# Ternary weights in four VectorE passes instead of five, their last sum by TensorE; the first repetition's rotary sine products and sums on VectorE instead of GpSimd

## The chip, the cores and the metric

The kernel runs on one core of one Trainium2 chip. The metric is the device time of one execution in microseconds (us). A core has five engines with their own instruction streams: TensorE (PE in the profile, its weight loads PEld), VectorE (DVE), ScalarE (ACT), GpSimd (POOL) and SyncE (SP, which issues transfers). Each works through its stream in order, and semaphores tie the streams together.

## The reference, cut to what matters

The input is four sequences of 512 rows by 256. Two layers follow one another; each adds `s * silu(g)` to its input, where `s` is an attention and `g` a feed-forward network, both of the normalised rows.

```python
xn = _layernorm(x)
s = _L0_attn_ref(xn, wq, wk, wv, wo)      # 16 query heads, 4 key heads, rotary, windowed mask
g = _silu(_L0_ffn_ref(xn, w_gate_up, w_proj))
x = x + s * g
xn = _layernorm(x)
x = x + _L1_attn_ref(xn, ...) * _silu(_L1_ffn_ref(xn, ...))
```

The change touches two places of the first layer. The rotary embedding makes `xr*c - xi*s` and `xr*s + xi*c` of each query and key head. The feed-forward weights are made ternary, once, in groups of 64:

```python
w = w_fp32.astype(bfloat16); w_g = w.reshape(-1, 64)
scale = clip(mean(abs(w_g)), 1e-08)
q = clip(round(w_g / scale), -1, 1)
w_hat = (q * scale).reshape(w.shape)
return w + (w_hat - w)
```

## The kernel before, in words

The outer loop runs over four sequences, the repetitions (`b`). In each, the first layer's attention goes through 16 **units** (`s`): four key heads times four blocks of 128 rows. The order on every engine is written out by hand. In unit `s`:

- TensorE makes the scores (`scores0`, L964), projects up to two heads ahead for the rotary embedding (`rope_job`, L929), does up to two of the sixteen feed-forward jobs (`ffn_job`, gate or up, L1026), turns the probabilities of the unit before (`turn_probs0`, L975) and multiplies those of two units before by the values (`attend0`, L989).
- VectorE masks the scores and takes row maxima (`mask_and_max`, L1435, four pairs of instructions), multiplies the projected heads by the cosine (`times_cos`, L1416), and gates the feed-forward rows (`gate` L1446, `times_up` L1453). At units 5, 9, 13 and after the last it turns and scales the outputs of a key head (`outputs0`, L1461 to L1472).
- ScalarE copies four blocks of windowed keys when a key head begins (`key_windows`), takes the exponentials (`exps`, L764), swaps the halves of the projected heads (`swap`, L745 and L747), takes the tanh for a gate (L780) and copies the turned probabilities (L770).
- GpSimd multiplies the swapped heads by the sine (L601), adds them to the cosine product (L605), and sums squares of the feed-forward rows (`squares`, L611 to L618).

Only the first repetition also makes the ternary weights, in six pieces of 128 x 1024. ScalarE's `prepare(n)` makes a bf16 copy, its absolute value and its sign (L692 to L695). VectorE's `scales(n)` (L1318 to L1322) sums the groups and makes the scale and a threshold; `quantise(n, k)` compares with the threshold (k = 0, L1331), multiplies by the sign (L1333), by the scale (L1335), subtracts the weight (L1337) and adds the weight again (L1339). `TERN_STEPS` says how many of these steps a unit takes, `PREPARED` in which unit a piece is prepared. In the units of `TURN_UNITS` TensorE turns two whole pieces (`turn_weights`, L902), and ScalarE copies them into `wguT` and `wpT` (`turned_weights`, L711). Late in the first repetition the second layer's weights are split into bf16 parts (`split_ffn1`; ScalarE L723, VectorE L1348).

Results of TensorE for these jobs go to banks that are handed round: three of them in turn for the rotary, feed-forward and turning jobs. `misc_take` makes TensorE wait until the job that had the bank before is released: a rotary job by its swap, a gate by `gate`, an up by `times_up`, a turning by ScalarE's copy. The order of the jobs (`misc_jobs`) thus decides which bank a job gets.

Of the kernel before, what the change touches and what calls it, by code (L numbers as in the profile page):

```python
# [7 lines left out]
BF16 = mybir.dt.bfloat16  # L8
# [57 lines left out]
def misc_jobs(b):  # L66

    jobs = []
    for s in range(NKV * TT):
        jobs += [("rope", r) for r in rope_at(s)] + ffn_at(b, s) + ([("ot", 0)] if s == OT_UNIT else [])  # L70
        if b == 0 and s in TURN_UNITS:
            jobs += [("wt", 2 * TURN_UNITS.index(s) + k) for k in range(2)]
# [45 lines left out]
FFN_FIRST = [0, 0, 0, 2, 1, 1, 2, 2, 2, 1, 1, 1, 1, 2, 0, 0]  # L118
PREPARED = {1: 2, 3: 3, 6: 4, 8: 5}
TERN_STEPS = (2, 2, 2, 2, 2, 3, 3, 2, 2, 2, 3, 3, 2, 0, 0, 0)  # L120


def ternary_at(s):

    first = sum(TERN_STEPS[:s])
    return [(1 + k // 6, k % 6) for k in range(first, first + TERN_STEPS[s])]


SPLIT_AT = {13: ((0, 0),), 14: ((0, 1), (1, 0)), 15: ((1, 1),)}
TURN_UNITS = (2, 7, 12)  # L130
# [18 lines left out]
def build(nc, A, out):  # L149
    ctx = ExitStack()  # L150
    with ctx:
# [67 lines left out]
        def cut(at, *dims):  # L219
# [45 lines left out]
        tern_w, tern_a, tern_s = (  # L265
            [w1_flat[:, (3 * k + n) * PIECE:(3 * k + n + 1) * PIECE] for k in range(2)] for n in range(3))
        tern_q = w0_flat
        small = H[:, HC - 1, :]
        tsum = [small[:, 0 + 40 * i:0 + 40 * i + PG] for i in range(NPIECE)]
        tthr = [small[:, 16 + 40 * i:16 + 40 * i + PG] for i in range(NPIECE)]  # L270
# [111 lines left out]
        wt_freed = sig("wt_freed", 6)  # L382
# [52 lines left out]

        TURNS = [0, 2, 1, 3, 4, 5]
# [155 lines left out]
        def _(pool):  # L592
# [54 lines left out]
            for b in range(B):  # L647
# [8 lines left out]
                for s in range(NKV * TT):  # L656
# [3 lines left out]
                    for r in rope_at(s):  # L660
                        rotate(b, r)
# [12 lines left out]
        def _(act):  # L674
# [12 lines left out]
            def prepare(n):  # L687
# [4 lines left out]
                nc.scalar.activation(tern_w[k], tern_raw[i], ACT.Copy).then_inc(tern_act, 1)  # L692
                act.wait_ge(tern_act, 3 * n + 1)
                nc.scalar.activation(tern_a[k], tern_w[k], ACT.Abs).then_inc(tern_act, 1)
                nc.scalar.activation(tern_s[k], tern_w[k], ACT.Sign).then_inc(tern_act, 1)  # L695
# [3 lines left out]
            def turned_weights(k):  # L699

                n = TURNS[k]
                misc_wait(act, 0, ("wt", k))
                src = misc(0, ("wt", k))[:, :].bitcast(BF16)
                if n < NGU:
                    dst = wguT[:, :, n * 512:(n + 1) * 512]
                    src = src.rearrange("p (c n) -> p c n", c=DC)
                else:
                    j = 2 * (n - NGU)
                    dst = wpT[:, 2 * j:2 * j + 4, :]
# [95 lines left out]
            for b in range(B):  # L805
# [5 lines left out]
                for s in range(NKV * TT + 1):  # L811
# [13 lines left out]
                    for k in range(2) if b == 0 and s in TURN_UNITS else ():  # L825
                        turned_weights(2 * TURN_UNITS.index(s) + k)
# [4 lines left out]
                    for n, k in SPLIT_AT.get(s, ()) if b == 0 else ():  # L831
                        split_ffn1(n, k)
# [55 lines left out]
        def _(pe):  # L888
            pe.wait_ge(ident_loaded, 16)

            def turn_weights(k):

                n = TURNS[k]
                pe.wait_ge(tern_ready, 2 * (k // 2) + 2)
                misc_take(pe, 0, ("wt", k))
                dst = misc(0, ("wt", k))[:, :].bitcast(BF16)
                for j in range(8):
                    if n < NGU:
                        at_ = (n * 4 + j % 4) * DIM + (j // 4) * P
                    else:  # L900
                        at_ = 2 * HID * DIM // P + (j % 2) * HID + (4 * (n - NGU) + j // 2) * P
                    mm = nc.tensor.transpose(dst[:, j * P:(j + 1) * P], tern_q[:, at_:at_ + P], identb[:, :])  # L902
                misc_done(mm, ("wt", k))
# [116 lines left out]
            for b in range(B):  # L1020
# [13 lines left out]
                def projected(t, first=0, last=HC):  # L1034
                    if b == 0 and t == 0:
                        pe.wait_ge(wt_freed.sem, wt_freed.at(0, 6))
# [699 lines left out]
```

## Time and profile before

| what | value |
|---|---|
| median of 3 runs (lowest to highest) | 830.34 us (828.94 to 831.46) |
| the profiled execution, its own time | 829.26 us |
| its span from first to last instruction | 827.5 us |
| busy share of the span: PE, DVE, ACT, POOL | 94%, 74%, 57%, 36% |
| mean granted TensorE clock | 0.979 of full speed |

Times inside the trace count from the span's start. The profiled execution's own time is 1.8 us longer than its span. A matmul's busy time overlaps its neighbours', so a busy PE is not an engine at its peak.

### The profile page before, as it was taken

Reading aid. Unit: us, or ns where it says so; the run is one execution under the profiler, and the core shown is the slowest. Engines: PE = TensorE matmul, PEld = TensorE weight load, DVE = VectorE, ACT = ScalarE, POOL = GpSimd, SP = SyncE. Lnnn points to the kernel's source line nnn. Section 1 sums busy time; section 2 is a strip of 40 time slices with the busy share of each in tenths; the row PEclk is TensorE's granted clock in tenths of the full one; section 3 lists DMA queues with packets and bytes.
Section 4 is the critical chain, followed back from the end, with each engine's and each line's share of the span. In section 5 each row is a group of like instructions: output and inputs, shape, how many; then the busy total and the mean of one; then the engine's idle time right before and its main releaser. Section 6 shows DMA issues by size and latency. Waiting matters only on the chain.

```text
span 827.5 us, 13259 instructions
## 1 busy us (share of the span) xinstructions
PE 774.2 (94%) x4608; PEld 478.4 (58%) x4608; DVE 613.6 (74%) x1644; ACT 474.1 (57%) x962; POOL 295.0 (36%) x255
## 2 busy tenths in 40 slices
PE   4877968989999999999999999999999999999996
PEld 2554656836436667856446667865545667774533
DVE  6969786778857677787957677787976667778862
ACT  3796755253786766133795765243686766233483
POOL 1258651032006886001104887101102988200201
PEclk9989889999999999999999999999999999999998
DMA  9131002076003120039001310028101310007400
GB/s 301 54 91 45 1 27 82 1 202 181 3 2 97 46 59 8 1 109 242 9 2 46 84 59 20 1 78 252 30 2 32 85 33 1 2 36 231 91 3 26
DMA packets 56819, 55.37 MB, mean 67 GB/s; under 512 B 14257, under 2 KB 43313, under 8 KB 56753
## 3 DMA queue, kind: packets, MB, share of 16 engines
q1 hardware_dynamic: 52768, 49.63, 21.0%
q10 hardware_dynamic: 3664, 3.84, 1.7%
q0 software_dynamic: 320, 1.05, 0.4%
q8 instruction: 37, 0.61, 0.3%
q14 instruction: 30, 0.24, 0.1%
HBM read 39.00 MB, written 15.24 MB: 66 GB/s over the span
## 4 chain that ended last, share of the span: by engine, by line
PE 69%; DVE 11%; issue 11%; ACT 5%; POOL 2%; DMA 1%; ACTq 0%; POOLq 0%; DVEq 0%
PE bank L929 13%; PE bank L1040 6%; PE bank L1247 5%; PE bank L1231 5%; PE bank L964 5%; PE bank L1142 5%; PE bank L1026 5%; PE bank L1170 4%; PE bank L1214 3%; PE bank L1007 3%; PE bank L975 2%; PE bank L1219 2%; PE bank L1162 2%; PE bank L989 2%; ACT region L764 1%
## 5 line engine op out<-in xcount | busy, mean ns | idle before, releaser
L1605 DVE TENSOR_REDUCE mx<-bank 128x1 f32<-128x512 f32 x256 | 161.2, 686 | 27.6 <-PE bank L1170 22.7
L605 POOL TENSOR_TENSOR region<-region 128x512 f32<-128x512 f32 x75 | 99.9, 1332 | 148.1 <-DVE region L1423 143.4
L929 PE MATMUL bank<-xnT,wrope 128*128 128x512 f32 x320 | 147.4, 603 | 2.6 <-ACT xnT L734 1.6
L879 ACT ACTIVATE region<-bank 128x512 f32<-128x512 f32 x256 | 132.9, 602 | 25.7 <-PE bank L1219 24.2
L764 ACT ACTIVATE region<-region,nb 128x128 f32<-128x128 f32 x256 | 81.5, 390 | 69.3 <-DVE nb L1435 69.2
L929 PEld LDWEIGHTS bank<-xnT,wrope 128*128 128x128 f32 x320 | 58.7, 194 | 64.9 <-issue 60.3
L601 POOL TENSOR_TENSOR region<-region,sin_sb 128x512 f32<-128x512 f32 x60 | 79.8, 1330 | 42.6 <-ACT region L747 42.0
L634 POOL TENSOR_TENSOR region<-region,bo_bc 128x256 f32<-128x256 f32 x16 | 11.6, 728 | 204.0 <-DVE region L1484 204.0
L1416 DVE TENSOR_TENSOR region<-bank,cos_sb 128x512 f32<-128x512 f32 x80 | 54.3, 686 | 34.1 <-PE bank L929 33.8
L964 PE MATMUL bank<-region 128*128 128x128 f32 x512 | 76.1, 295 | 3.3 <-POOL region L605 1.7
L745 ACT ACTIVATE region<-bank 64x512 f32<-64x512 f32 x80 | 47.5, 594 | 49.0 <-DVE region L1416 39.6
L964 PEld LDWEIGHTS bank<-region 128*128 128x128 f32 x512 | 65.6, 200 | 16.0 <-issue 11.1
L1231 PE MATMUL bank<-region,V 128*17 128x512 f32 x512 | 67.4, 598 | 0.7 <-ACT region L879 0.7
L1214 PE MATMUL bank<-Qp,Kp 64*128 64x512 f32 x256 | 61.4, 430 | 0.4
L1040 PE MATMUL bank<-wpT,H 128*128 128x256 f32 x256 | 58.6, 382 | 0.0
L1441 DVE COPY region<-bank 128x512 f32<-128x512 f32 x48 | 33.0, 687 | 30.5 <-PE bank L975 30.5
L1461 DVE STREAM_TRANSPOSE o_turned<-bank 128x512 f32<-128x512 f32 x32 | 22.7, 710 | 44.1 <-PE bank L1231 42.5
L1026 PE MATMUL bank<-xnT_hi,wguT 128*128 128x512 f32 x128 | 49.6, 469 | 5.3 <-DVE th L1446 2.2
L1435 DVE CUSTOM_DVE_ANT_0 region<-bank,mask_rest 128x128 f32<-128x128 f32 x192 | 44.0, 284 | 10.4 <-PE bank L964 10.3
L1040 PEld LDWEIGHTS bank<-wpT,H 128*128 128x128 f32 x256 | 47.7, 190 | 6.8 <-issue 0.8
L1170 PE MATMUL bank<-Kp,Qp 64*128 64x512 f32 x192 | 50.3, 477 | 0.2
L1142 PE MATMUL bank<-region,w0T 128*128 128x512 f16 x192 | 46.9, 388 | 2.3 <-ACT H L854 2.3
(144 smaller groups left out, 1341.0 us busy)
## 6 DMA issues: line engine op xcount, KB each, us to landing
wrope<-in_wrope SPq DMA_DIRECT2D x80, 128.0 KB, 2.2
scratch<-region SPq DMA_DIRECT2D x16, 512.0 KB, 5.0
Qp<-scratch SPq DMA_DIRECT2D x56, 128.0 KB, 3.6
Kp<-scratch SPq DMA_DIRECT2D x56, 128.0 KB, 3.7
scratch<-region SPq DMA_DIRECT2D x16, 256.0 KB, 5.8
X<-in_x SPq DMA_DIRECT2D x4, 512.0 KB, 4.1
out<-X SPq DMA_DIRECT2D x16, 128.0 KB, 1.9
VW<-v_rows SPq DMA_DIRECT2D x16, 102.0 KB, 2.7
```

Source lines behind the costliest of these rows:

```text
L605: nc.gpsimd.tensor_tensor(dst, dst, tiles(sw[:, r % 2, :], i), ALU.add)\
L764: nc.scalar.activation(Sm[:, u % 2, i, :], Sm[:, u % 2, i, :], ACT.Exp, bias=nb0[:, u % 2, i:i + 1], scale=-1.0)\
L879: nc.scalar.activation(P1[:, n % 8, :], turned_bank(n)[:, :], ACT.Exp, scale=SCALE1)\
L929: mm = nc.tensor.matmul(misc(b, name)[:, 0:width], lhs(c), xnT[:, c, :], start=(c == 0), stop=(c == DC - 1))
L964: mm = nc.tensor.matmul(s_bank[u % 2][:, i * P:(i + 1) * P], q, keys, start=True, stop=True)
L1026: mm = nc.tensor.matmul(misc(b, name)[:, :], wguT[:, c, col:col + P], part[:, c, :], start=(n == 0), stop=(n == 2 * DC - 1))
L1040: mm = nc.tensor.matmul(misc(b, ("proj", t))[:, 0:DIM], H[:, c, t * P:(t + 1) * P], wpT[:, c, :], start=(c == 0), stop=(c == HC - 1))
L1142: mm = nc.tensor.matmul(misc(b, name)[:, :], w0T[:, k, c, i * P:(i + 1) * P], x16[:, c, :], start=(n == 0), stop=(n == 3 * DC - 1))
L1170: nc.tensor.matmul(scores_bank(m)[:, :], Qp[rows, 2 * g + hp, t * P:(t + 1) * P], Kp[rows, 2 * g + hp, :], start=True, stop=True)\
L1214: nc.tensor.matmul(turned_bank(n)[:, :], Kp[rows, 2 * g + hp, keys], Qp[rows, 2 * g + hp, :], start=True, stop=False)
L1231: mm = nc.tensor.matmul(o_bank[h * SLOT:h * SLOT + DVE1, :], V1[:, k, GH * g + h, :], P1[:, n % 8, :], start=(k == 0), stop=(k == TT - 1))
L1605: nc.vector.tensor_reduce(mx1[:, g % 2, column:column + 1], scores_bank(m)[:, :], AX.X, ALU.max)\
```

## The change

**Four passes.** `scales` no longer makes the threshold. The comparison becomes one `scalar_tensor_tensor` that multiplies the scale by 257/512 and compares in the same pass. The last pass on VectorE is now the subtraction (written into `tern_d`). TensorE adds `w` as it turns the piece: for each 128 x 128 block one matmul of `tern_w` and one of `tern_d` with the identity go to the same sum. The result is fp32, so a bank holds half a piece: there are twelve turning jobs of eight matmuls in place of six of eight, and six units of `TURN_UNITS` in place of three. ScalarE's copies become twelve of 128 x 512. The sum `w + (w_hat - w)` is no longer rounded to bf16.

**Rotary.** In the first repetition VectorE does the sine products and the sums of heads 5 to 19, in the unit in which they are projected and behind that unit's ternary steps; GpSimd does none. Later repetitions are as they were.

**Tables.** `FFN_FIRST`, `PREPARED`, `TERN_STEPS` and `TURN_UNITS` are new. The four early parts of `split_ffn1` are spread: ScalarE's in units 11, 13, 14, 15, VectorE's in 12, 14, 15 and 16.

```diff
-FFN_FIRST = [0, 0, 0, 2, 1, 1, 2, 2, 2, 1, 1, 1, 1, 2, 0, 0]
-PREPARED = {1: 2, 3: 3, 6: 4, 8: 5}
-TERN_STEPS = (2, 2, 2, 2, 2, 3, 3, 2, 2, 2, 3, 3, 2, 0, 0, 0)
+FFN_FIRST = [0, 0, 0, 0, 1, 1, 2, 2, 1, 1, 2, 2, 2, 2, 0, 0]
+PREPARED = {1: 2, 4: 3, 6: 4, 9: 5}
+TERN_STEPS = (2, 2, 2, 2, 2, 2, 2, 2, 2, 2, 2, 2, 1, 0, 0, 0)
...
-SPLIT_AT = {13: ((0, 0),), 14: ((0, 1), (1, 0)), 15: ((1, 1),)}
-TURN_UNITS = (2, 7, 12)
+SPLIT_HIGH = {11: (0, 0), 13: (0, 1), 14: (1, 0), 15: (1, 1)}
+SPLIT_LOW = {12: (0, 0), 14: (0, 1), 15: (1, 0), 16: (1, 1)}
+TURN_UNITS = (1, 3, 5, 8, 10, 13)
...
-                    for r in rope_at(s):
+                    for r in rope_at(s) if b else ():
                         rotate(b, r)
...
+                i, name = TERN_ORDER[n], ("wt", 2 * n + half)
+                pe.wait_ge(tern_ready, n + 1)
+                misc_take(pe, 0, name)
+                for j in range(4):
+                    at_ = j * DIM + half * P if i < NGU else (4 * half + j) * P
+                    dst = misc(0, name)[:, j * P:(j + 1) * P]
+                    nc.tensor.matmul(dst, tern_w[n][:, at_:at_ + P], identb[:, :], start=True, stop=False)
+                    mm = nc.tensor.matmul(dst, tern_d[n % 2][:, at_:at_ + P], identb[:, :], start=False, stop=True)
...
-                nc.vector.tensor_scalar(tthr[i], tscl[i], 257.0 / 512.0, None, ALU.mult).then_inc(tern_scaled, 1)
...
-                    op = nc.vector.tensor_tensor(grouped(a), grouped(a), spread(tthr[i]), ALU.is_gt)
+                    nc.vector.scalar_tensor_tensor(out=grouped(a), in0=spread(tscl[i]), scalar=257.0 / 512.0,
+                                                   in1=grouped(a), op0=ALU.mult, op1=ALU.is_lt).then_inc(tern_step, 1)
...
-                    op = nc.vector.tensor_tensor(tern_q[:, i * PIECE:(i + 1) * PIECE], w, a, ALU.add)
...
+                    for r in rope_at(s) if b == 0 and s < NKV * TT else ():
+                        times_sin(0, r)
+                        rotary_sum(r)
```

Three places show how the order moves. The first is VectorE in unit 2 of the first repetition. `region<-bank,cos_sb` is the cosine product of head 9, `w1T` and `w0T` hold the pieces in work, `H` holds sums and scales, and `region,nb<-bank,mask_rest` with the row behind it is the first mask of unit 3. Before:

```order
L1416 TENSOR_TENSOR region<-bank,cos_sb 128x16x32
L1337 TENSOR_TENSOR w1T<-w1T 128x1024
L1339 TENSOR_TENSOR w0T<-w1T 128x1024
L1435 ISA region,nb<-bank,mask_rest 128x128
L1435 ISA nb 128x1
```

After, on VectorE at the same place (the sine product of head 9 reads `sin_sb`):

```order
L1409 TENSOR_TENSOR region<-bank,cos_sb 128x16x32
L1333 TENSOR_TENSOR w1T<-w1T,w0T 128x1024
L1313 TENSOR_REDUCE H<-w1T 128x16
L1315 TENSOR_SCALAR H<-H 128x16
L1416 TENSOR_TENSOR region<-region,sin_sb 128x512
L1422 TENSOR_TENSOR region<-region 128x16x32
L1428 ISA region,nb<-bank,mask_rest 128x128
L1428 ISA nb 128x1
```

The addition (L1339) is gone, the next piece's scales stand a unit earlier, and the sine product and sum of head 9 have come in ahead of the next unit's masks.

The second place is TensorE where a turning follows the values (`region,VW`) and stands ahead of the next unit's scores (`region` alone). Before, at the end of unit 7:

```order
L975 MATMUL bank<-ident,region 128x128 x4
L989 MATMUL bank<-region,VW 17x128 x4
L902 MATMUL bank<-identb,w0T 128x128 x16
L964 MATMUL bank<-region 128x128 x4
L929 MATMUL bank<-xnT,wrope 128x512 x4
```

After, on TensorE in unit 3, from its scores to the beginning of the turning of a piece that VectorE finishes in unit 2:

```order
L959 MATMUL bank<-region 128x128 x4
L970 MATMUL bank<-ident,region 128x128 x4
L984 MATMUL bank<-region,VW 17x128 x4
L896 MATMUL bank<-identb,w0T 128x128
L897 MATMUL bank<-identb,w1T 128x128
```

The last two rows come eight times by turns: sixteen matmuls, now of one piece, and behind them the scores of unit 4 as before.

The third place is VectorE behind the last masks of unit 15: parts of the split (`w1T` and `w0T`) and the last `outputs0`, which begins with the transpose into `o_turned`. Before:

```order
L1348 TENSOR_TENSOR w0T<-w1T,w0T 128x1024
L1461 STREAM_TRANSPOSE o_turned<-bank 128x512
L1464 RECIPROCAL rden<-o_turned 128x16
L1472 TENSOR_TENSOR region<-o_turned,rden 128x4x64
L1358 TENSOR_SCALAR newton<-bank 128x4
```

After, on VectorE at the same place:

```order
L1341 TENSOR_TENSOR w1T<-w1T,w0T 128x1024
L1341 TENSOR_TENSOR w0T<-w1T,w0T 128x1024
L1454 STREAM_TRANSPOSE o_turned<-bank 128x512
L1457 RECIPROCAL rden<-o_turned 128x16
L1465 TENSOR_TENSOR region<-o_turned,rden 128x4x64
```

One more part of the split stands behind unit 15: the parts have moved back by up to a unit against ScalarE's copies that they need.

## Rows read from the trace of the kernel before

**Rows 1.** Busy time by stretch: window, its length, PE, PEld, DVE, ACT, POOL, PEclk, DMA.

```profile
31.20:140.80 109.60, 85.62 (x499) 58.90 (x499) 86.69 (x214) 78.38 (x155) 63.57 (x45) 0.88 0.16 44
262.70:334.50 71.80, 70.68 (x453) 48.21 (x453) 49.22 (x183) 46.91 (x114) 56.55 (x47) 1.00 0.18 49
```

**Rows 2.** VectorE's waits, 28 to 142 us: total us, times, longest.

```profile
DVE region L1435 <- PE bank L964: 9.2, 3, 3.8
DVE w0T L1348 <- ACT w0T L723: 4.8, 2, 2.6
DVE region L1416 <- PE bank L929: 3.7, 4, 1.4
DVE th L1446 <- ACT th L780: 3.4, 2, 2.2
```

**Rows 3.** Timeline of VectorE, the first piece: start, duration, form, idle before.

```profile
12.73 1.22 DVE L1318 TENSOR_REDUCE H<-w1T 128x16 f32<-128x1024 bf16 x1 [2.04 <-ACT w1T L695]
...
14.40 1.23 DVE L1331 TENSOR_TENSOR w1T<-w1T,H 128x1024 bf16<-128x1024 bf16 x1
15.66 0.69 DVE L1333 TENSOR_TENSOR w1T<-w1T 128x1024 bf16<-128x1024 bf16 x1
...
28.61 1.22 DVE L1335 TENSOR_TENSOR w1T<-w1T,H 128x1024 bf16<-128x1024 bf16 x1
29.86 0.69 DVE L1337 TENSOR_TENSOR w1T<-w1T 128x1024 bf16<-128x1024 bf16 x1
30.58 0.69 DVE L1339 TENSOR_TENSOR w0T<-w1T 128x1024 bf16<-128x1024 bf16 x1
31.19 1.28 DVE L1416 TENSOR_TENSOR region<-bank,cos_sb 128x512 f32<-128x512 f32 x2
```

**Rows 4.** VectorE's groups, 31.2 to 140.8 us: count, busy us, mean ns, idle before.

```profile
L1335 DVE TENSOR_TENSOR w1T<-w1T,H 128x1024 bf16<-128x1024 bf16 x5 | 8.0, 1609 | 0.2
...
L1339 DVE TENSOR_TENSOR w0T<-w1T 128x1024 bf16<-128x1024 bf16 x6 | 7.0, 1166 | 0.2
...
L1320 DVE TENSOR_SCALAR H<-H 128x16 bf16<-128x16 f32 x5 | 2.9, 578 | 0.2
```

**Rows 5.** Timeline of VectorE: a sine product, its sum, and what follows.

```profile
19.85 0.68 DVE L1423 TENSOR_TENSOR region<-region,sin_sb 128x512 f32<-128x512 f32 x1
20.56 0.69 DVE L1429 TENSOR_TENSOR region<-region 128x512 f32<-128x512 f32 x1
21.17 0.68 DVE L1416 TENSOR_TENSOR region<-bank,cos_sb 128x512 f32<-128x512 f32 x1
```

**Rows 6.** GpSimd's groups, up to 141 us.

```profile
L601 POOL TENSOR_TENSOR region<-region,sin_sb 128x512 f32<-128x512 f32 x15 | 21.1, 1408 | 36.5 <-ACT region L747 36.5
L618 POOL TENSOR_TENSOR region<-region 128x512 f32<-128x512 f32 x7 | 11.0, 1578 | 0.6
```

**Rows 7.** Timelines of TensorE and VectorE: the third turning and the masks behind it.

```profile
120.05 1.89 PE L902 MATMUL bank<-identb,w0T 128*128 128x128 bf16 x16 [3.39 <-DVE w0T L1339]
123.56 0.29 DVE L1435 CUSTOM_DVE_ANT_0 region<-bank,mask_rest 128x128 f32<-128x128 f32 x1 [2.97 <-PE bank L964]
```

**Rows 8.** Timeline of ScalarE around unit 5: prepare, exponentials, swap.

```profile
54.16 1.05 ACT L692 ACTIVATE w1T<-wpT 128x1024 bf16<-128x1024 f32 x1
58.81 1.26 ACT L764 ACTIVATE region<-region,nb 128x128 f32<-128x128 f32 x4
60.10 0.59 ACT L745 ACTIVATE region<-bank 64x512 f32<-64x512 f32 x1
```

**Rows 9.** Timeline of TensorE, unit 6: scores, one head's projection, a feed-forward job.

```profile
66.75 1.16 PE L964 MATMUL bank<-region 128*128 128x128 f32 x8
67.75 1.88 PE L929 MATMUL bank<-xnT,wrope 128*128 128x512 f32 x4
69.06 1.03 PE L1026 MATMUL bank<-xnT_hi,wguT 128*128 128x512 f32 x2
```

**Rows 10.** Timeline of VectorE: a scale held up, and the last outputs of the units.

```profile
69.98 1.23 DVE L1320 TENSOR_SCALAR H<-H 128x16 bf16<-128x16 f32 x1
...
140.79 0.71 DVE L1461 STREAM_TRANSPOSE o_turned<-bank 128x512 f32<-128x512 f32 x1
```

More of the change, by code:

```diff
@@ L71, in misc_jobs @@
         if b == 0 and s in TURN_UNITS:
-            jobs += [("wt", 2 * TURN_UNITS.index(s) + k) for k in range(2)]
+            jobs += [("wt", 2 * TURN_UNITS.index(s) + half) for half in range(2)]
     jobs += [("proj", 0), ("proj", 1), ("ot", 1), ("wo0", 0), ("wo0", 1), ("proj", 2), ("proj", 3)]
@@ L264, in build @@
         tern_raw = [raw_room[TERN_ORDER.index(i)] for i in range(NPIECE)]
[L265 to L267 removed]
+        tern_w = [w0_flat[:, n * PIECE:(n + 1) * PIECE] for n in (0, 2, 4, 1, 3, 5)]
+        tern_s, tern_a, tern_d = (
+            [w1_flat[:, (2 * n + k) * PIECE:(2 * n + k + 1) * PIECE] for k in range(2)] for n in range(3))
         small = H[:, HC - 1, :]
         tsum = [small[:, 0 + 40 * i:0 + 40 * i + PG] for i in range(NPIECE)]
[L270 removed]
         tscl = [small[:, 32 + 40 * i:32 + 40 * i + PG // 2].bitcast(BF16) for i in range(NPIECE)]
@@ L381, in build @@
         y_ready = sig("y_ready", 2)
[L382 removed]
+        wt_freed = sig("wt_freed", 2 * NPIECE)
         tern_act = sem("tern_act")
@@ L824, in _ @@
                         first_blocks(b, s - 1)
-                    for k in range(2) if b == 0 and s in TURN_UNITS else ():
-                        turned_weights(2 * TURN_UNITS.index(s) + k)
+                    for half in range(2) if b == 0 and s in TURN_UNITS else ():
+                        turned_weights(TURN_UNITS.index(s), half)
                     if s == OT_UNIT:
@@ L830, in _ @@
                         prepare(PREPARED[s])
-                    for n, k in SPLIT_AT.get(s, ()) if b == 0 else ():
-                        split_ffn1(n, k)
+                    if b == 0 and s in SPLIT_HIGH:
+                        split_ffn1(*SPLIT_HIGH[s])
                 turned_outputs(b, 1)
@@ L889, in _, with turn_weights @@
             pe.wait_ge(ident_loaded, 16)
[L891 to L903, printed above, removed]
+            def turn_weights(n, half):
+                i, name = TERN_ORDER[n], ("wt", 2 * n + half)
[6 more added lines that the diff above has]
+                    mm = nc.tensor.matmul(dst, tern_d[n % 2][:, at_:at_ + P], identb[:, :], start=False, stop=True)
+                misc_done(mm, name)
             def turn_rows(b):
@@ L1063, in _ @@
                         attend0(b, s - 2)
-                    for k in range(2) if b == 0 and s in TURN_UNITS else ():
-                        turn_weights(2 * TURN_UNITS.index(s) + k)
+                    for half in range(2) if b == 0 and s in TURN_UNITS else ():
+                        turn_weights(TURN_UNITS.index(s), half)
                 pe.wait_ge(sq_ready.sem, sq_ready.at(b, 1))
@@ L1506, in _ @@
             rotary_sum(4)
-            for k in range(2, 5):
+            for k in range(2, 4):
                 quantise(0, k)
@@ L1526, in _ @@
                             quantise(n, step - 1)
+                    for r in rope_at(s) if b == 0 and s < NKV * TT else ():
+                        times_sin(0, r)
+                        rotary_sum(r)
                     for kind, i in ffn_at(b, s) if s < NKV * TT else ():
                         (gate if kind == "gate" else times_up)(b, i)
-                    for n, k in SPLIT_AT.get(s, ()) if b == 0 else ():
-                        split_ffn1(n, k)
+                    if b == 0 and s in SPLIT_LOW:
+                        split_ffn1(*SPLIT_LOW[s])
                     if s >= TT + 1 and (s - TT - 1) % TT == 0:
```

50 lines of the change are left out of this document (23 added, 27 removed).

## The prediction

> **What bounds the kernel now.** I read the busy time by stretch first. The units of the first repetition take 109.6 us, from VectorE's first cosine product of unit 0 at 31.19 to the last `outputs0` at 140.79 [rows 3, 10]; those of the second repetition take about 71.8 us [rows 1]. In the second, TensorE is busy 70.7 us of them and granted its full clock (2.4 GHz): it is the bound. In the first it is busy 85.6 us at a mean granted clock of 0.88, while VectorE is busy 86.7 us, ScalarE 78.4 and GpSimd 63.6. No engine is full there, so the waits have to be read, and every edit lies in that stretch. What comes after it waits for its end and should move with it unchanged.
>
> VectorE's waits come next: 9.2 us for scores, 4.8 for ScalarE's copies in the split, 3.7 for projections, 3.4 for a tanh, 21.1 us in all [rows 2]. The 9.2 us are three waits, each behind a turning. The third shows how: TensorE waits 3.39 us for the addition L1339 of the piece that it is to turn, turns two pieces in 1.89, only then makes the next scores, and VectorE, which has nothing ahead of its masks, waits 2.97 us [rows 7].
>
> Last come VectorE's durations. The first piece, made while GpSimd does nothing, gives what a ternary step costs alone: from 12.73 to 14.40 for the scales (1.67 us), then by start to start 1.26, about 0.72, 1.25, 0.72 and 0.61, together 6.23 us [rows 3]. In the units the same lines are longer: L1335 has a mean of 1.609 us against 1.22, L1339 1.166 against 0.69, and L1320, a scale of 16 columns, 0.578 against 0.17 [rows 3, 4]. (For L1320 I take 0.17 from the scales' 1.67 us less the reduction's 1.22, in two steps.) One L1320 took 1.23 us, held up [rows 10]. Over the seven such lines this excess sums to 13.5 us; with the outputs and a split part about 15. So of the 109.6 us, 21 are waits, 15 are hold-ups, and some 73 are VectorE's work.
>
> **What the change removes and adds.** Ternary: a piece loses the threshold (0.21 us, half of the 0.45 us that the two scale steps take) and one of two passes of 0.61 to 0.72; I take 0.93, and 5.30 us for a piece are left. The fused comparison I cost at the 1.26 us of the comparison that it replaces, as both read the scale spread over 64 columns. Its bounds are 0.72, the faster passes of this size, and twice 1.26; over five pieces that is from 2.7 us less to 6.3 us more. Five pieces lie in the units: 4.7 us less work. The first piece's shorter work starts unit 0 0.6 us earlier.
>
> Rotary: a sine product and its sum take 1.32 us on VectorE (19.85 to 21.17, the next instruction's start) [rows 5]. Fifteen pairs are 19.8 us more. GpSimd loses its thirty instructions (L601 alone 21.1 us [rows 6]), whose end the swaps and scores waited for.
>
> VectorE's work is then 73 + 20 - 5 = 88 us. Fewer hold-ups and fewer waits have to pay for it.
>
> Hold-ups: of GpSimd's 45 instructions in the stretch [rows 1] the fifteen of the squares stay. At the present rate (15 us for 45) they would cost 5 us; at most each blocks VectorE for its whole 1.1 to 1.3 us, 17 us; at least nothing. I take 2 us, because squares begin when `times_up`, mostly the last work of a unit, is done, and the masks and cosines that follow on VectorE read a bank, and showed no excess. The row of L1320 says that a small instruction of VectorE lasted as long as GpSimd's beside it. The Trainium skill, "SBUF — State Buffer", section "Who interferes with whom", says that a VectorE instruction with two inputs in SBUF contends with a GpSimd instruction that reads SBUF, and the later one waits out the earlier. By that rule the sine products and sums, with two such inputs, are new candidates for hold-ups by the squares; the trace agrees so far as the stretched ternary passes go.
>
> Waits: I walked through the sixteen units with the rows' durations, each engine in its order and each bank after its release: masks 0.85 us, a cosine 0.60, ScalarE's exponentials 1.29, a swap (two instructions) 1.23, a `prepare` 3.0 (three of 1.05) [rows 8], scores 1.1, a projection 1.7, a feed-forward job 1.2, half a turning 0.95 [rows 7, 9]. Two units show how it goes.
>
> - Unit 5: VectorE begins at 62.2: masks and two cosines to 64.3, scales and comparison to 67.0, two rotary pairs to 69.6, up to 70.3, outputs to 71.75. ScalarE's swaps end at 65.7 and 67.0, just ahead of the pairs. The two turnings wait for those swaps' banks and end at 67.95, the next scores at 69: nobody waits. A piece turned here was finished a unit earlier.
> - Unit 9: VectorE begins at 90.1, but head 17's bank is that of gate 3, released only there. The projections end at 91.8 and 93.5, so the cosines wait some 1.4 us in all; the unit ends at 100.85. In unit 10 one turning's bank waits for gate 4, and the scores of unit 11 come 1.6 us late.
>
> The walk puts the starts of units 4, 8 and 12 at 53.4, 82.1 and 113.6, the end of unit 15 at 129, and the last `outputs0` at 132.5: 102 us from the new start at 30.6, of which 88 are work and 14 waits. With each split part behind ScalarE's by a unit, its 4.8 us of waits nearly vanish, but the last units are then a chain of exponentials, copies and turned probabilities, and the last attention of unit 15 sets 132.5. With 2 us of hold-ups it is 134.5, against 140.79: **6.3 us less**. TensorE's 48 more turning matmuls cost 1.89 us per sixteen, 5.7 us [rows 7], and lie in its gaps: it has 24 us idle in the stretch [rows 1]. Without that cover they would be on the path whole. ScalarE's copies are the same columns in more instructions, some 0.1 us per piece, beside its own idle time.
>
> 829.26 - 6.3 is 823.0 in terms of the profiled execution, whose time is 1.1 us below the median of the three runs. I give **823.5**, between the two readings.
>
> **The rivals.**
>
> *The turnings hold up six units instead of three (slower).* There are twelve turning jobs in the same three banks. In units 5, 8, 10 and 13 they follow a swap or a gate of the same unit, and the next scores stand right behind them. For it: all three turnings now cost a wait of this kind, 9.2 us. Against it: those also waited for an addition that is now a unit older. If four units lose the 2.4 to 3 us of such a wait [rows 2, 7], that is about 11 us where the walk has 1.6: 823.5 + 9 = 833. It decides from 6.3 us on, 1.6 us in each of four units: then nothing is gained.
>
> *The hold-ups stay (no change).* VectorE gets thirty more instructions of the kind that a square can block, and fifteen squares remain. At 5 us in place of 2 it is 826.5; together with a fused comparison at 2.5 us (up to 6.3 us more, part of it in waits) 828 to 829. The equal lengthening of L1335 and L1320 speaks for it, the places of the squares against it.
>
> *The waits go further than in the walk (more gained).* The walk's 14 us are mostly single-unit mismatches with durations of a lower TensorE clock; in the second repetition a unit of the same TensorE jobs takes 4.5 us [rows 1]. With half of them gone it is 816.5. Against it: every unit with two rotary pairs holds 6.7 to 9.5 us of VectorE's work.
>
> *Nothing happens*, because ScalarE's chain sets the pace: 78.4 us busy of 109.6 is too little for that, but with a `prepare` of 3 us in units 4, 6 and 9 it can delay the swaps; the time would be about 829.
>
> **How the numbers follow.** The forecast (819 to 826.7) gets 0.58, more gained 0.14, the hold-ups or nothing (826.8 to 831.7) 0.16, the turnings 0.12. About 0.3%, 2.5 us, is what a measurement of this kernel can tell from no change. Faster is then 0.58 + 0.14 = 0.72, the same 0.16, slower 0.12. For 8 in 10 I leave out half of the third rival below and the slower case above: 817.5 to 831.0, which holds both bounds of the comparison's cost and the 5 us of hold-ups.
>
> **What would show it.** The changed profile should have: the last `outputs0` of the first repetition at 133 to 136; sine and sum of 0.68 us each, fifteen more of either on VectorE, none on GpSimd up to 140 us; a fused comparison of about 1.23; GpSimd with fifteen instructions in the stretch; L1339 gone, and no wait of TensorE for VectorE before a turning; VectorE's wait for scores below 4 us and for split copies near 0; everything behind the stretch moved as a block. I am wrong if turnings still stand ahead of late scores, if the fused comparison is much above 1.3 us, if the sine products stretch to 1 us and more, or if later stages give the gain back.

## The result and the profile after

The changed kernel takes 827.89 us (median, 827.12 to 828.84) against 830.48 us (828.94 to 831.46) for the kernel before on the same chip: a ratio of 0.9974, 95% interval 0.9962 to 0.9986. It is faster, by 2.6 us or 0.26%, where 7 us were forecast; that is just under the 0.3% of the prediction's own bound, though the interval excludes a ratio of 1. The time lies inside the forecast range, 4.4 us above the forecast itself, and in the band (826.8 to 831.7) that the prediction gave to its rivals of hold-ups that stay and of nothing happening. The profiled execution took 828.84 us, with a span of 826.7 us.

In the changed kernel the scores are L959, the projections L924, a turning L896 and L897, the values L984; VectorE's masks L1428, cosine L1409, sine L1416, sum L1422, comparison L1324, subtraction L1333, split L1341, gate L1439, `times_up` L1446 and `outputs0` L1454.

The units, from VectorE's first cosine product to the last `outputs0`, in the columns of [rows 1] (window, length, busy us of PE, PEld, DVE, ACT and POOL, PEclk, DMA):

```profile
31.42:138.59 107.17, 85.55 (x546) 58.45 (x546) 87.72 (x233) 79.25 (x163) 18.92 (x15) 0.92 0.17 48
```

VectorE is busy 87.7 us where it was 86.7 [rows 1], with 233 instructions where the window of [rows 1] counts 214; GpSimd has fifteen left of 45. VectorE's groups, as in [rows 4]:

```profile
L1422 DVE TENSOR_TENSOR region<-region 128x512 f32<-128x512 f32 x15 | 10.4, 692 | 0.5
L1416 DVE TENSOR_TENSOR region<-region,sin_sb 128x512 f32<-128x512 f32 x15 | 10.3, 684 | 0.6 <-ACT region L744 0.6
...
L1324 DVE SCALAR_TENSOR_TENSOR w1T<-H,w1T 128x1024 bf16<-128x1024 bf16 x5 | 6.5, 1301 | 0.1
L1329 DVE TENSOR_TENSOR w1T<-w1T,H 128x1024 bf16<-128x1024 bf16 x5 | 6.1, 1220 | 0.1
...
L1333 DVE TENSOR_TENSOR w1T<-w1T,w0T 128x1024 bf16<-128x1024 bf16 x6 | 4.6, 763 | 0.1
...
L1315 DVE TENSOR_SCALAR H<-H 128x16 bf16<-128x16 f32 x5 | 0.9, 175 | 0.2
```

The pairs cost what was forecast (0.69 and 0.68 us). The hold-ups are nearly gone: the scale product has fallen from 1.609 us [rows 4] to 1.220, the small scale from 0.578 to 0.175. The fused comparison has a mean of 1.30 us, but four of the five take 1.22 or 1.23, and one is held up beside a square of GpSimd (start and duration):

```profile
88.54 1.61 DVE L1324 SCALAR_TENSOR_TENSOR w1T<-H,w1T 128x1024 bf16<-128x1024 bf16 x1
```

```profile
87.78 1.28 POOL L617 TENSOR_TENSOR region<-region 128x512 f32<-128x512 f32 x1
```

VectorE's waits (total, times, longest), beside [rows 2]:

```profile
DVE region L1409 <- PE bank L924: 6.7, 6, 1.5
DVE region L1428 <- PE bank L959: 4.0, 3, 2.2
DVE th L1439 <- ACT th L777: 2.8, 2, 1.6
DVE o_turned L1454 <- PE bank L984: 1.6, 1, 1.6
DVE w0T L1341 <- ACT w0T L720: 1.5, 1, 1.5
DVE region L1416 <- ACT region L744: 0.6, 1, 0.6
DVE th L1439 <- DVE H L1315: 0.3, 1, 0.3
```

They are 17.5 us in all, where 14 were forecast. TensorE's waits in the same stretch show one that had no counterpart before:

```profile
PE bank L896 <- ACT region L744: 7.4, 5, 3.2
PE bank L896 <- DVE th L1439: 4.8, 2, 2.6
PE bank L984 <- DMA VW<-v_rows: 2.5, 1, 2.5
```

The turnings (L896) wait for banks only, released by a swap or a gate, no longer for VectorE's ternary passes. But the values of unit 3 wait for the value windows, `VW`, the first use of which falls in that unit. SyncE's queue and TensorE's timeline show why and what it holds up (start, duration, and the idle time before in brackets):

```profile
45.35 0.35 SPq L524 DMA_DIRECT2D wpT<-in_wp  x1
...
46.22 1.49 SPq L507 DMA_DIRECT2D VW<-v_rows  x3
47.75 0.47 SPq L509 DMA_DIRECT2D VW<-v_rows  x1
```

```profile
48.58 0.66 PE L970 MATMUL bank<-ident,region 128*128 128x128 f32 x4
51.77 0.42 PE L984 MATMUL bank<-region,VW 128*17 128x128 f32 x8 [2.53 <-DMA VW<-v_rows]
...
53.03 2.02 PE L959 MATMUL bank<-region 128*128 128x128 f32 x8
```

The four loads of the windows stand behind the load of the last raw piece (`wpT<-in_wp`), which SyncE may issue only when ScalarE has copied the piece that lay in its room. They land 3.8 to 4.0 us after their issue, at about 51.7. The same queue, and the same values on TensorE, in the kernel before:

```profile
43.83 0.35 SPq L526 DMA_DIRECT2D wpT<-in_wp  x1
...
44.70 1.49 SPq L509 DMA_DIRECT2D VW<-v_rows  x3
46.23 0.58 SPq L511 DMA_DIRECT2D VW<-v_rows  x1
```

```profile
53.56 0.41 PE L989 MATMUL bank<-region,VW 128*17 128x128 f32 x8
```

There TensorE asked for them at 53.56, behind a turning and two feed-forward jobs, and nobody waited. In the changed kernel it stands ready at 49.2: the first turning no longer stalls it, and the new table has no feed-forward jobs in unit 3. The loads are issued 1.5 us later, as ScalarE's copy of the piece ends 1.5 us later, now behind the copies of the first turning. Behind the values stand the turning and the scores of unit 4, and VectorE's masks wait for those:

```profile
55.08 0.29 DVE L1428 CUSTOM_DVE_ANT_0 region<-bank,mask_first 128x128 f32<-128x128 f32 x1 [1.09 <-PE bank L959]
...
135.72 1.23 DVE L1341 TENSOR_TENSOR w0T<-w1T,w0T 128x1024 bf16<-128x1024 f32 x1 [1.49 <-ACT w0T L720]
138.59 0.72 DVE L1454 STREAM_TRANSPOSE o_turned<-bank 128x512 f32<-128x512 f32 x1 [1.65 <-PE bank L984]
```

Unit 4 begins at 55.08 where 53.4 was forecast (0.8 us of this is the later start of unit 0, 31.42 for 30.6), and the last `outputs0` at 138.59 where 134.5 was forecast and 140.79 stood before [rows 10]. Behind the units 1.3 us of these 2.2 are given back: the twenty projections that open the second repetition begin 105.73 us after the last `outputs0` (244.32), where it was 104.47 (245.26). The last experiments bear on this.

### The profile page after: what moved, and what is told of

Its sections match the earlier page's. It is cut to its first block, busy times and chain, and to the rows that moved or that the text cites. A ratio compares the mean times of both kernels' runs of the same rounds, so it can differ in the third digit from the quotient of the medians.

```text
span 826.7 us, 13345 instructions
## 1 busy us (share of the span) xinstructions
PE 774.6 (94%) x4656; PEld 478.2 (58%) x4656; DVE 613.8 (74%) x1662; ACT 474.4 (57%) x968; POOL 250.6 (30%) x225
## 4 chain that ended last, share of the span: by engine, by line
PE 69%; DVE 13%; issue 8%; ACT 5%; DMA 3%; POOL 1%; SPq 1%; ACTq 0%; POOLq 0%; DVEq 0%
PE bank L924 15%; PE bank L1035 7%; PE bank L959 6%; PE bank L1242 5%; PE bank L1226 5%; PE bank L1021 5%; PE bank L1137 4%; PE bank L1165 4%; PE bank L1209 3%; PE bank L1002 3%; PE bank L970 3%; PE bank L1214 2%; PE bank L984 2%; ACT region L761 1%; DVE region L1416 1%
## 5 line engine op out<-in xcount | busy, mean ns | idle before, releaser
L924 PE MATMUL bank<-xnT,wrope 128*128 128x512 f32 x320 | 150.9, 615 | 6.3 <-DVE H L1446 2.4
L604 POOL TENSOR_TENSOR region<-region 128x512 f32<-128x512 f32 x60 | 76.6, 1276 | 146.8 <-DVE region L1416 143.3
L924 PEld LDWEIGHTS bank<-xnT,wrope 128*128 128x128 f32 x320 | 59.8, 197 | 70.1 <-issue 65.3
L1409 DVE TENSOR_TENSOR region<-bank,cos_sb 128x512 f32<-128x512 f32 x80 | 54.4, 687 | 37.9 <-PE bank L924 37.6
L959 PE MATMUL bank<-region 128*128 128x128 f32 x512 | 75.4, 293 | 1.6 <-ACT region L756 1.6
L959 PEld LDWEIGHTS bank<-region 128*128 128x128 f32 x512 | 64.8, 198 | 13.8 <-issue 10.7
L600 POOL TENSOR_TENSOR region<-region,sin_sb 128x512 f32<-128x512 f32 x45 | 58.7, 1303 | 6.1 <-ACT region L744 5.5
L1454 DVE STREAM_TRANSPOSE o_turned<-bank 128x512 f32<-128x512 f32 x32 | 22.8, 711 | 45.8 <-PE bank L1226 42.5
L614 POOL TENSOR_TENSOR region<-H 128x512 f32<-128x512 f32 x28 | 30.1, 1074 | 62.7 <-DVE H L1446 62.7
```

The source lines that it names most:

```text
L604: nc.gpsimd.tensor_tensor(dst, dst, tiles(sw[:, r % 2, :], i), ALU.add)\
L924: mm = nc.tensor.matmul(misc(b, name)[:, 0:width], lhs(c), xnT[:, c, :], start=(c == 0), stop=(c == DC - 1))
L959: mm = nc.tensor.matmul(s_bank[u % 2][:, i * P:(i + 1) * P], q, keys, start=True, stop=True)
```

## The experiments

All times are medians, but for the last two programs, which ran once; a ratio is to the kernel before on the same chip, with its 95% interval.

**The rotary back on GpSimd (`e1_rot_pool`).** Theory W: the forecast's terms hold, and the shortfall sits in waits. Rival L: the rotary pairs cost more than their hold-ups, and this hides a larger gain of the rest.

```diff
-                    for r in rope_at(s) if b else ():
+                    for r in rope_at(s):
                         rotate(b, r)
...
-                    for r in rope_at(s) if b == 0 and s < NKV * TT else ():
-                        times_sin(0, r)
-                        rotary_sum(r)
```

> The changed kernel with the first repetition's rotary products and sums back on GpSimd; the four passes and the tables stay. Theory W (waits: the moved rotary work paid for itself, and the missing 4 us went into waits whose causes are single placements): VectorE has 20 us less work, but some 10 to 13 us of hold-ups by GpSimd return, and the scores of a new key head wait for GpSimd's sums; time within 2 us of the changed kernel. Theory L (load: 20 us more of work made VectorE the bound of the units): at least 4 us faster than the changed kernel, 824 or less.

It takes 821.13 us (820.59 to 821.92), ratio 0.9888 (0.9874 to 0.9902). The four passes and the tables alone gain 9.7 us, and the rotary move takes 6.8 of them back: here it goes as L expected. The hold-ups are there again, in VectorE's groups and in GpSimd's, whose sine products have a mean of 1.713 us (1.303 in the three later repetitions, which have no ternary passes):

```profile
L1329 DVE TENSOR_TENSOR w1T<-w1T,H 128x1024 bf16<-128x1024 bf16 x5 | 9.4, 1886 | 0.1
L1333 DVE TENSOR_TENSOR w1T<-w1T,w0T 128x1024 bf16<-128x1024 bf16 x6 | 6.9, 1146 | 0.1
L1327 DVE TENSOR_TENSOR w1T<-w1T 128x1024 bf16<-128x1024 bf16 x5 | 6.8, 1360 | 0.1
...
L1313 DVE TENSOR_REDUCE H<-w1T 128x16 f32<-128x1024 bf16 x5 | 6.0, 1209 | 0.6 <-ACT w1T L694 0.6
```

Two timelines of that run show how each engine holds up the other. GpSimd's product, begun 0.13 us behind the comparison L1324, takes 2.21 us, where its shortest takes 1.26; VectorE's L1327, which comes before it ends, takes 1.64 us instead of 0.69:

```profile
49.26 1.22 DVE L1324 SCALAR_TENSOR_TENSOR w1T<-H,w1T 128x1024 bf16<-128x1024 bf16 x1
50.51 1.64 DVE L1327 TENSOR_TENSOR w1T<-w1T 128x1024 bf16<-128x1024 bf16 x1
```

```profile
49.39 2.21 POOL L600 TENSOR_TENSOR region<-region,sin_sb 128x512 f32<-128x512 f32 x1 [1.89 <-ACT region L744]
```

The units in this run:

```profile
31.59:133.48 101.89, 81.74 (x546) 56.84 (x546) 80.58 (x203) 79.22 (x163) 68.17 (x45) 0.93 0.17 47
```

VectorE is busy 80.6 us here and 87.7 with the move. Start to start the pairs are the 19.8 us of the forecast (the 20.7 us of the groups above count overlaps twice), so some 12.7 us of stretched passes stand against them. That leaves 7.1 us, and the time answers with 6.8, but the match is partly luck. In the traces the units are 5.3 us shorter here (101.89 against 107.17), as VectorE's waits grow from 17.5 to 19.9 us and TensorE waits 4.9 us for `VW`; the part behind the units is another 2.2 us shorter (103.58 against 105.73), and the last experiments show that part to vary by chance. The working of the prediction had both numbers (19.8, and 15 less 2), but it set them against each other only in the sum over the whole change, in which the move's loss could not be seen.

**The rotary move alone, in the kernel before (`e2_rot_only`).** The diff is the same move, made in the other direction on the kernel before (the sum's addresses, which now have to serve any head, are left out here).

```diff
-                    for r in rope_at(s):
+                    for r in rope_at(s) if b else ():
                         rotate(b, r)
...
+                    for r in rope_at(s) if b == 0 and s < NKV * TT else ():
+                        times_sin(0, r)
+                        rotary_sum(r)
```

> The kernel before with only the rotary move: sine products and sums of the first repetition on VectorE, five ternary passes, old tables. Theory W: VectorE's hold-ups fall from 15 us to about 1, its work grows by 20; the three waits behind the turnings stay; 3 to 6 us slower than before. Theory L: slower by 10 us or more, as the whole load is then on the bound engine.

833.66 us (832.85 to 834.74), ratio 1.0038 (1.0026 to 1.0050): 2.9 us slower, just below W's 3 to 6 and far from L's 10. By itself the move is a loss too, a smaller one: VectorE's busy time rises from 86.7 to 94.3 us, so some 12 of its 15 us of hold-ups have gone where W had 14, and its waits fall by some 5.

**The pieces turned behind the next scores (`e3_turn_behind`).** The rival that turnings hold up the scores of six units, tried by giving the scores the first place.

```diff
                         scores0(b, s)
+                        for half in range(2) if b == 0 and s - 1 in TURN_UNITS else ():
+                            turn_weights(TURN_UNITS.index(s - 1), half)
                         for r in rope_at(s) if s else ():
                             rope_job(b, r)
...
-                    for half in range(2) if b == 0 and s in TURN_UNITS else ():
-                        turn_weights(TURN_UNITS.index(s), half)
```

> The changed kernel with each piece turned behind the next unit's scores in place of ahead of them; same jobs, same banks. Theory W: VectorE's waits for scores (4.0 us in the trace of the changed kernel) fall below 1 us, and the time by 2 to 3 us, to about 825.5. Theory L: VectorE is busy anyway, the time moves by less than 0.5 us.

828.32 us (825.76 to 831.37), ratio 0.9971 (0.9958 to 0.9983): nothing gained on the changed kernel. VectorE's waits:

```profile
DVE region L1407 <- PE bank L924: 9.0, 5, 2.2
DVE th L1437 <- ACT th L777: 3.6, 3, 1.6
...
DVE region L1426 <- PE bank L959: 0.9, 1, 0.9
```

The wait for scores fell by 3.1 us, those for projections and tanh rose by 3.1 together. Here the wait only moved to other jobs; the expectation of 2 to 3 us missed. TensorE's wait for `VW` was still there, 3.0 us.

**The windows ahead of the raw piece (`e4_win_first`).** SyncE's load of the last raw piece moves behind the four window loads.

```diff
-                    if b == 0 and r == 9:
+                    if b == 0 and r == 11:
                         load_piece(5)
```

> The changed kernel with the load of the last raw piece, which waits on SyncE's queue until ScalarE has copied piece 2, put behind the load of the value windows in place of ahead of it. Theory W: TensorE's wait of 2.5 us for the windows in unit 3 is gone, unit 4 begins 1 to 2 us earlier, and the time falls by 1 to 2 us. Theory L: less than 0.5 us.

825.61 us (823.35 to 828.57), ratio 0.9943 (0.9926 to 0.9960), 2.3 us below the changed kernel. TensorE's wait for `VW` is gone, and VectorE's waits are:

```profile
DVE region L1409 <- PE bank L924: 5.4, 4, 2.7
DVE region L1428 <- PE bank L959: 3.1, 2, 2.2
DVE th L1439 <- ACT th L777: 2.6, 2, 1.3
DVE w0T L1341 <- ACT w0T L720: 1.9, 1, 1.9
DVE o_turned L1454 <- PE bank L984: 0.6, 1, 0.6
DVE region L1416 <- ACT region L744: 0.5, 1, 0.5
DVE th L1439 <- DVE H L1315: 0.3, 1, 0.3
```

They sum to 14.4 us, near the 14 of the forecast, and the stretch of the units is 104.1 us (31.03 to 135.17), where 104 had been worked out; the trace of `e10_stores_late`, which has this edit too, gives 104.10. Counted from unit 0, unit 4 begins 1.2 us sooner than in the changed kernel, unit 5 2.9 us and the last `outputs0` 3.0. So it was this one wait, with what followed from it, that the walk's sum lacked. Its single steps fit less well than the sum: units 4 and 8 begin at 53.51 and 81.80, where the walk had 53.4 and 82.1, but unit 12 at 116.21 where it had 113.6. Of the two theories of the first experiment, L holds for what the rotary move costs, which the forecast's sum contained, and W for what the forecast missed.

**The same edit in the kernel before (`e8_before_win`).**

> The kernel before, with the last raw piece's load behind the value windows and nothing else. Theory W (the windows' lateness is made by the change: before, unit 3's values were asked for some 2 us after the windows had landed, because the first turning had stalled TensorE): within 1 us of before, 829.5 to 831.5, ratio 0.999 to 1.001. Rival G (that order of SyncE's queue costs every version of the kernel the same): 2 us less, as in the changed kernel, 828.0 to 828.8, ratio about 0.997.

830.08 us (828.95 to 831.34), ratio 0.9994 (0.9986 to 1.0003): nothing. The windows' order costs time only once TensorE asks for them sooner, as W said.

**The split as it was (`e9_split_old`).** The early parts of `split_ffn1` in units 13, 14, 14 and 15 again, ScalarE's and VectorE's in the same unit, all else as changed.

```diff
-SPLIT_HIGH = {11: (0, 0), 13: (0, 1), 14: (1, 0), 15: (1, 1)}
-SPLIT_LOW = {12: (0, 0), 14: (0, 1), 15: (1, 0), 16: (1, 1)}
+SPLIT_AT = {13: ((0, 0),), 14: ((0, 1), (1, 0)), 15: ((1, 1),)}
...
```

> The changed kernel with the four early parts of the split where they were before (units 13, 14, 14 and 15, ScalarE's and VectorE's in the same unit). Theory W (the spread of the split is worth part of the 4.8 us that VectorE waited for ScalarE's copies in it): VectorE waits 3 to 5 us for these copies again, ahead of the gates and masks of units 14 and 15, and the time is 2 to 4 us above the changed kernel's 827.9, near 830 to 832. Rival L (the last units are a chain of exponentials, copies and turned probabilities, beside which the split costs nothing): within 1 us of the changed kernel.

831.63 us (828.93 to 834.38), ratio 1.0010 (0.9996 to 1.0023), 3.7 us above the changed kernel. VectorE waits for ScalarE's copies as it did in [rows 2]:

```profile
DVE w0T L1340 <- ACT w0T L719: 4.8, 2, 2.6
...
DVE X L1340 <- ACT w0T L719: 1.6, 1, 1.6
```

So of the 9.7 us that passes and tables gain together, some 3.7 (measured with the rotary on VectorE) come from the spread of the split; without it the change gains nothing. How the other 6 divide between the dropped pass and the other tables, no run here tells.

**Both findings put together (`e6_pool_win`, `e7_pool_win_turn`).** The rotary on GpSimd with the windows first; then the turnings behind the scores besides.

> The changed kernel with the first repetition's rotary back on GpSimd and the last raw piece's load behind the value windows. Theory W (the value windows are what is late next once the turnings no longer stall, and a rotary pair costs more on VectorE than the hold-ups it removes): TensorE waited 4.9 us for the windows when the rotary was on GpSimd alone, so 2.5 to 5 us less than the 821.1 of that kernel: 816 to 818.6, a ratio to before of 0.983 to 0.986; no wait of TensorE for VW left, the last outputs0 at 129 to 131. Rival L (the two gains overlap: the units behind unit 4 are set by ScalarE's swaps and take up any early start): under 1 us less, 820 to 821.5. Rival R (the rotary move pays once the windows are in time): slower than the changed kernel with the windows in time, above 825.6.

> As the run with the rotary on GpSimd and the windows first, and each piece's turning put behind the next unit's scores. Theory W: with VectorE's work lower by the rotary pairs, a wait for scores that is removed no longer comes back in full as a wait for projections, as it did in the changed kernel; 0 to 2 us less than its neighbour, 815 to 818. Rival L: the wait only moves, as before: within 1 us of the neighbour or slower, since the projections and their swaps stand behind the turning.

821.84 us (820.36 to 823.32), ratio 0.9899 (0.9885 to 0.9914), and 820.61 us (820.34 to 822.53), ratio 0.9884 (0.9871 to 0.9896). Neither can be told from the 821.13 of the rotary on GpSimd alone: W missed in the first by 3 us and more, and the second, 1.2 us below the first, decides nothing. In the trace of the first the units are shorter, and the wait for `VW`, 4.9 us with the rotary on GpSimd alone, is gone:

```profile
30.65:131.10 100.45, 82.78 (x546) 57.35 (x546) 81.43 (x204) 79.23 (x163) 67.67 (x45) 0.93 0.16 48
```

The units take 100.45 us instead of 101.89, and end at 131.10, where W had forecast 129 to 131. But from there to the second repetition's twenty projections it is 105.79 us, in its neighbour without the windows first 103.58. What was won in the units was lost behind them, in this pair of traces.

**What stands behind the units (`e10_stores_late`, `e11_pool_stores_late`).** In every trace TensorE waits 2.3 us for ScalarE 34 us behind the last `outputs0`. In ten of fourteen traces its granted clock is then lower, and six matmuls take 2.6 to 2.74 us instead of 1.47. Thereafter, in all traces with the four passes but one and without the edit below, the first products of `Kp` wait for its load: 0.65 to 1.27 us in the five where the clock fell, 0.18 to 0.35 in three where it did not. In the three kernels without the four passes the clock fell too, and there is no such wait. SyncE writes the heads to `scratch` in two parts and loads `Qp` and `Kp` from it. The loads behind the first part (the expectation below speaks of the stores' landing) start 32.2 to 32.4 us behind the last `outputs0` in all kernels with the four passes and 34.0 to 34.3 us in the three without, and the second part of the stores goes out 1.6 us earlier with them. The edit, on the kernels with the windows first, holds this second part until eight loads have landed:

```diff
                 for half in range(2):
+                    if b == 0 and half:
+                        sp.wait_ge(dealt[0].sem, dealt[0].at(0, N_DEAL * 16))
                     spill(b, half)
```

> The changed kernel with the value windows first (825.6) and, in the first repetition, SyncE's second stores to scratch held until the first eight loads that it dealt behind them have landed. In the traces the first stores land 32.4 us behind the last outputs0 in every kernel with the four passes, and 34.0 to 34.3 in every kernel without; the second stores go out 1.6 us earlier with them and run beside ScalarE's loads of Kp, for which TensorE then waits 1.0 to 1.3 us. Theory S (that collision gives the 1.2 us back): the wait for Kp ahead of the first L1165 falls from 1.24 to under 0.4, and the time to 824.4, with 0.5 us either way. Rival C (the wait comes from TensorE's clock, which falls behind the preceding 2.3 us wait for ScalarE and so delays ScalarE's loads): the wait stays near 1 us wherever matmuls L1137 take 2.74 us, and the time stays within 0.5 us of 825.6.

> The same on the kernel with the rotary on GpSimd and the value windows first (821.8). Theory S: 1.2 us less, 820.6, ratio to before 0.988; with no wait for Kp. Rival C: within 0.5 us of 821.8.

823.39 us (822.31 to 826.62), ratio 0.9918 (0.9898 to 0.9939), and 820.70 us (820.26 to 821.65), ratio 0.9885 (0.9868 to 0.9902). TensorE's timeline in the first, and in the changed kernel:

```profile
168.97 2.74 PE L1139 MATMUL bank<-region,w0T 128*128 128x512 f16 x6 [2.33 <-ACT H L853]
...
179.36 0.50 PE L1167 MATMUL bank<-Kp,Qp 64*128 64x512 f32 x2
```

```profile
172.64 2.74 PE L1137 MATMUL bank<-region,w0T 128*128 128x512 f16 x6 [2.34 <-ACT H L851]
...
184.18 0.51 PE L1165 MATMUL bank<-Kp,Qp 64*128 64x512 f32 x2 [1.00 <-DMA Kp<-scratch]
```

The clock falls in both (matmuls of 2.74 us), but the wait for `Kp` is gone, as theory S has it. C has a part as well: with the stores early, the wait is long only where the clock fell. From the last `outputs0` to the twenty projections it is now 104.53 us, as in the kernel before. The 1.2 us are read from the trace. The medians are 2.2 and 1.1 us lower (the first is below the 824.4 that S gave), but their intervals overlap those of the kernels without the edit. Why the loads start sooner with the four passes was not tried, and stays open.

**The same programs again (`e12_after_again`, `e13_pool_win_again`).** A second trace each of the changed kernel and of the one with the rotary on GpSimd and the windows first, to see what goes by the program and what by chance.

> The changed kernel unaltered, for a second trace. If the start of unit 0 (31.42) and the waits in the units are a matter of the program, then unit 0 starts at 31.2 to 31.6, TensorE waits 2.4 to 2.6 us for the value windows again, and the last outputs0 is at 138.4 to 138.8; if they scatter, the start is anywhere in 30.2 to 31.6 and the end follows it, 107.2 us later. The fall of TensorE's clock behind the wait for ScalarE at 172.6 is there again (matmuls L1137 of 2.74 us) if it goes by the program, and may be gone (1.47) if it goes by chance.

> The kernel with the rotary on GpSimd and the value windows first, unaltered, for a second trace. Its first trace ended the units 2.4 us ahead of its neighbour without the windows first, and gave 2.2 us back behind them, 1.3 of it to TensorE's lower clock behind the wait for ScalarE. If that fall goes by chance it may be gone here, and the first 20 projections of the second repetition then start at about 234.9 instead of 236.9; if it goes by the program they start at 236.5 to 237.1.

828.19 and 818.29 us; the second lies below all four executions of its program's first run, in W's range there, but is only one. The changed kernel's second trace:

```profile
174.48 1.47 PE L1137 MATMUL bank<-region,w0T 128*128 128x512 f16 x6 [2.35 <-ACT H L851]
...
183.42 0.50 PE L1165 MATMUL bank<-Kp,Qp 64*128 64x512 f32 x2
```

The clock does not fall here behind the same wait, nor in the other program's second trace: 103.11 us lie behind the units instead of 105.73, and 103.46 instead of 105.79. So the fall, 1.3 us at this place, goes by chance, and with it part of the wait for `Kp`. The wait for the windows is there again and longer, 4.4 us; unit 0 starts at 31.86 and the last `outputs0` at 140.43, almost where it stood before. Counted from unit 0, that is 4.4 us later than with the windows first, as 2.5 us of wait went with 3.0: the stretch follows this wait. The start of unit 0 lay between 30.2 and 33.0 over all these traces, though the edits of the experiments lie behind it: that is scatter.

## Why the prediction fell short

- **VectorE's work: right.** 88 us forecast. 107.2 us less 17.5 of waits and about 1 of hold-ups is 88.7. The pairs were 1.32 us start to start, as forecast, and the fused comparison 1.22 us for 1.26 where nothing held it up.
- **Hold-ups: right, with the mechanism.** 2 us forecast, about 1 measured: two of the six L1333 take 0.91 us instead of 0.69, one L1324 1.61 instead of 1.22, one L1341 1.38 instead of 1.22, each beside a square. The sine products stayed at 0.684 because none of them, nor of the sums, overlaps a square in the trace; the places of the squares, on which the prediction relied, decided it. The Trainium skill, "SBUF — State Buffer", section "Who interferes with whom", calls the ports that VectorE and GpSimd share an exclusive lock, and says that issue order decides who blocks and that a reduction of VectorE never contends on trn2. The trace with the rotary on GpSimd agrees: L1313 stays at 1.209 us, and the two timelines of `e1_rot_pool` show a product of either engine waiting out the other's.
- **Turnings: right that they cease to wait for the ternary passes.** No wait of TensorE for those is left, and the rival of 833 us did not come. The waits for banks that the walk allowed are there.
- **Split: nearly right.** 4.8 us of waits became 1.5, and undoing the spread costs 3.7 us.
- **Waits in the units: wrong, and this is the step that failed.** "The walk puts the starts of units 4, 8 and 12 at 53.4, 82.1 and 113.6 ... 88 are work and 14 waits". The 14 us were 17.5. Up to the values of unit 3 it held, but for the later start; there it should have asked when the value windows land. It followed five engines and the banks but not SyncE's queue, where the windows stand behind a load that waits for ScalarE. With the first turning's stall out of the way, the transfer was what came last, and TensorE waited 2.5 us for it. With the windows first the waits are 14.4 us and the stretch 104.1, where 104 was worked out; the time falls by 2.3 us.
- **"The first piece's shorter work starts unit 0 0.6 us earlier": not seen.** It began 0.2 us later in one trace and 0.7 in the other; a scatter of up to 2.8 us covers a gain of 0.6.
- **"... everything behind the stretch moved as a block": wrong by 1.3 us in the profiled execution**, 1.0 of it the wait for `Kp`. The stores to `scratch` and the loads of `Kp` run into one another there; in the second trace, where the clock did not fall, they did not. The profiled execution missed its 823.0 by 5.8 us: 0.8 at the start, 3.3 in the units, 1.3 here, and 0.5 in the later repetitions and outside the span. With both transfers put right the kernel takes 823.39 us (822.31 to 826.62), beside the 823.5 of the forecast. That they agree so closely is partly luck, as with the windows first unit 12 began 2.6 us after its forecast, and the hold-ups came to 1 us in place of 2.
- **The rivals of that band did not come.** At 827.89 us the time fell where hold-ups that stay, or ScalarE's pace, had been put. The hold-ups were about 1 us; VectorE's waits for ScalarE were 4.9 us (tanh, split and swap), where the kernel before had 8.2 for the first two [rows 2].
- **A term that was right and yet not read:** 19.8 us of pairs against 13 us of hold-ups is a loss of 6.8 us, from the prediction's own numbers. VectorE's busy time shows 7.1. In the time the move cost 6.8 us on the changed kernel, but 2.9 on the kernel before, 3.8 with the windows first and 2.7 with the stores late besides: VectorE's waits take up part of it, so its work alone does not give the price. By the prediction's own sum the rest of the change would have gained 6.3 + 6.8 = 13.1 us; 9.7 were measured. The versions that keep the rotary on GpSimd, at 820.6 to 821.8 us, beat both kernels; which of them is best these runs do not tell.

## What to carry to other kernels

When a stall is taken away, list everything that the released engine will ask for next, transfers included, with its landing time: here a load that had landed 2 us and more ahead of its use, behind a stall, came 2.5 us late without the stall. Give each part of a change its own balance ahead of the sum; work moved to another engine has to be paid by the hold-ups that it removes, and here it was paid by two thirds. A wait that is removed by putting one job behind another is a gain only if nothing waits for the job put behind: here 3.1 us less for the scores came back as 3.1 us more for projections and tanh.

## What was not expected of the hardware

- The granted clock of TensorE behind the same wait of 2.3 us fell to 0.59 of full speed over 4 us in one execution of a program (matmuls at the lower level, 1.2 GHz) and stayed at 1.00 (2.4 GHz) in another. That alone moves a run by 1.3 us.
- The first stores to `scratch`, issued 26.9 to 27.1 us behind the last `outputs0`, let their loads start 5.3 us later in the programs with the four passes and 7.0 to 7.4 us later in the three without, steadily. Why was not tried.
- The hold-up between VectorE and GpSimd works both ways: with the rotary on GpSimd, its sine products take a mean of 1.71 us beside the ternary passes and 1.30 in the later repetitions, and VectorE's 16-column scale takes 0.504 us, against 0.175 with the rotary moved.
